# Context keys for two batches in one product of fp32r parts, and another order of the turns

## The chip, the cores and the metric

The kernel runs on one core of a Trainium2 chip. The metric is the device time of one execution in microseconds (us).

## What is computed

A decoder layer over 32 batches of 256 tokens by 256 features: a decayed linear attention block, a causal attention, an attention over 120 context rows per batch, a small feed-forward part and a routed feed-forward network (16 blocks of 64 hidden units, the best 4 kept for each token), with six layer norms. The part that the change touches is the attention over the context:

```python
Q = jnp.einsum('bse,ed->bsd', q_in, WQ)      # q_in: the tokens h, WQ: Wcq
K = jnp.einsum('bse,ed->bsd', k_in, WK)      # k_in: context, WK: Wck
V = jnp.einsum('bse,ed->bsd', v_in, WV)      # v_in: context, WV: Wcv
scores = jnp.einsum('bqd,bkd->bqk', Q, K) / jnp.sqrt(jnp.float32(d))
...
p = jax.nn.softmax(scores, axis=-1)
return jnp.einsum('bqk,bkd->bqd', p, V)
```

## The kernel before

All inputs are fp32. Most products are made of fp32r parts: each operand is split into a rounded part (`_hi`) and the rest (`_lo`), and `split` gives the three products hi·hi, hi·lo and lo·hi, which add up in PSUM. ScalarE (ACT) writes the rounded part when it copies a result out of PSUM, VectorE (DVE) or GpSimd (POOL) the rest. Two products stay plain fp32: the context keys, `N = Mc · context` with `Mc = Wcq · Wck / sqrt(d)` made once as `McT`, and the scores of the context attention, `hT · N_sb` (step `cs`).

The work of a batch is cut into steps with short names (`qkv`, `sc`, `ret`, `out1`, `ctx`, `x1t`, `g`, `v`, `s`, `pt`, `pv`, `zt`, `cs`, `cpt`, `cpv`, `z3t`, `w1`, `x2t`, `lg`, `lt`, `mt`, `h0` to `h3`, `y0`, `y1`, and the norms `ln1` to `ln6`). The kernel runs in turns. In one turn each engine does every one of its steps once, each for another batch: `TURN` is a table written out by hand that gives, for each engine, the order of its steps and their lag, and in turn i a step works on batch i − lag. So up to seven batches are under way at a time, and the table alone sets the order on each engine, which works strictly in that order. Steps wait for each other by counting semaphores. Where a lag and a place both move over the border of a turn (`h1` with lag 4 at the end of the list, or lag 5 at its head), nothing moves in time.

What the steps of the change do: `cx` rounds the context (ACT, `ctx_hi`) and takes the rest (POOL, `ctx_lo`). `ctx` makes the keys of one batch (for each of two row halves c, two fp32 products of 120 columns: 4 in the code, 8 records in the trace, since an fp32 product counts as two there) and the values, six fp32r products of 256 columns, both into the PSUM bank `pV`, which `v` uses too. ACT copies keys and values out (`N_sb`, `Vc_hi`), DVE makes `Vc_lo`. The feed-forward steps `h0` to `h3` are 14 matmuls of 256 columns each (14 for each of the four), `y0` and `y1` 24 each. `x2t`, `pt`, `x1t`, `zt`, `z3t`, `lt` and `mt` are fp32 transposes by the identity. `ln5` is the fifth norm, which `x2t` turns; ACT applies each norm with two instructions (`normed`, line 1023), after POOL has made its scale.

Of the kernel before, what the change touches and what calls it, by code (L numbers as in the profile page):

```python
# [33 lines left out]
    ],  # L34
    "scalar": [
# [4 lines left out]
    ],  # L40
    "vector": [
# [3 lines left out]
    ],  # L45
    "gpsimd": [
        ("ln2", 3), ("x2sum", 4), ("cx", 1), ("y1", 6), ("cpv", 3), ("ln5", 4), ("ln3", 3), ("out1", 1),
        ("pv", 2), ("xs", 0), ("w1", 3), ("ln4", 3),
# [4 lines left out]
def decoder_kernel(nc, x, xT, ctxT, basisT, qcT, kcT, vcT, ocT, decay_logit, out_scale,  # L53
# [18 lines left out]
    with ctx:  # L72
# [25 lines left out]
        McT = sb("McT", [P, KC, E])  # L98
# [19 lines left out]
        def shared(n, t=work):  # L118
# [56 lines left out]
        ctx_hi, ctx_lo = sb("ctx_hi", [P, KC, SC], F32R), sb("ctx_lo", [P, KC, SC], F32R)  # L175
# [57 lines left out]
        REST = {n: i + 1 for i, n in enumerate(("qkv_lo", "o_lo", "o_lo2", "M_lo", "Wcv_lo", "v_lo", "W1_lo", "rw_lo"))}  # L233
# [6 lines left out]
            "xh xl qkv_mm v qk vh vl sc_mm dsc dsch dscl ret_mm ret retl out1_mm x1p ctxh ctxl ctx_mm Vc Vcl x1t_mm x1Th x1Tl "  # L240
# [56 lines left out]
        def _(sp):  # L297
# [51 lines left out]
            def load(b, par):  # L349
                after(sp, s["x1p"], b - 1)  # L350
                sp.dma_start(x_sb[par][:, :, :], x[b].rearrange("(t p) e -> p t e", p=P)).then_inc(s_x[par], 16)
                after(sp, s["xl"], b - 1)
                sp.dma_start(xT_sb[par][:, :, :], xT[b].rearrange("(k p) t -> p k t", p=P)).then_inc(s_xT[par], 16)
                after(sp, s["ctx_mm"], b - 1)
                sp.dma_start(ctx_sb[par][:, :, :], ctxT[b].rearrange("(k p) t -> p k t", p=P)).then_inc(s_ctx[par], 16)
# [27 lines left out]
        def _(pool):  # L383
# [87 lines left out]
            def cx(b, par):  # L471

                after(pool, s["ctxh"], b + 1)
                pool.tensor_tensor(ctx_lo[:, :, :], ctx_sb[par][:, :, :], ctx_hi[:, :, :].bitcast(F32), ALU.subtract)\
                    .then_inc(s["ctxl"], 1)
                if isinstance(b, int) and b in (1, 2):
                    pool.wait_ge(made["rounded"], ROUNDED["w1_hi"])
                    k = 2 - b
                    for part in (slice(FF // 2, FF), slice(0, FF // 2)):
                        pool.tensor_tensor(w1_lo[:, k, part], raw_w1[:, k, part],  # L480
                                           w1_hi[:, k, part].bitcast(F32), ALU.subtract)\
                            .then_inc(made["ffn_rest"], 1)
# [57 lines left out]
        def _(pe):  # L540
# [97 lines left out]
            def ctx_(b, par):  # L638
                spin(b, {0: 8})
                ready(pe, b, ("rounded", ROUNDED["Mc"]), ("rest", REST["Wcv_lo"]))  # L640
                pe.wait_ge(s_ctx[par], loads(b, par))
                after(pe, s["Vl"], b)
                after(pe, s["ctxl"], b + 1)
                for c in range(KC):
                    product(pV[:, SC * c:SC * c + SC],
                            [(McT[:, k, cols(c)], ctx_sb[par][:, k, :]) for k in range(KC)])
                terms = []
                for k in range(KC):
                    terms += split(ctx_hi[:, k, :], ctx_lo[:, k, :], Wcv_hi[:, k, :], Wcv_lo[:, k, :])
                product(pV[0:SC, 256:512], terms).then_inc(s["ctx_mm"], 1)  # L650
# [166 lines left out]
            def output(c):  # L817
# [14 lines left out]
                qkv=qkv, sc=sc, ret=ret_, out1=out1, ctx=ctx_, x1t=x1t, g=g, v=v, s=s_, pt=pt, pv=pv, zt=zt,  # L832
# [13 lines left out]
        def _(act):  # L846
# [15 lines left out]
            def weights():  # L862
# [6 lines left out]
                act.activation(flat(McT), pD[:, :], ACT.Copy, scale=SCALE).then_inc(done, 1)  # L869
# [55 lines left out]

# [120 lines left out]
            def ln6(b, par):  # L1046
# [7 lines left out]
                cx=cx, qkv=qkv, ret=ret_, ctx=ctx_, x1t=x1t, g=g, v=v, s=s_, pt=pt, zt=zt, cs=cs, cpt=cpt,  # L1054
# [3 lines left out]
        def _(dve):  # L1058
# [292 lines left out]
```

## Time and profile before

| | |
|---|---|
| median of 3 runs | 973.45 us (973.42 to 974.73) |
| the profiled execution | 973.48 us |
| its span in the trace | 971.7 us |
| TensorE busy | 96% of the span |
| DVE, POOL, ACT busy | 79%, 68%, 67% |
| granted TensorE clock, mean | 0.993 of full |

The span runs from the first to the last instruction. PE is TensorE's matmul, PEld its weight load. The mean duration of a matmul is not what it costs: they overlap, so that the distance from one start to the next (the step, below) is its price.

### The profile page before, as it was taken

Reading aid. Unit: us, or ns where it says so; the run is one execution under the profiler, and the core shown is the slowest. Engines: PE = TensorE matmul, PEld = TensorE weight load, DVE = VectorE, ACT = ScalarE, POOL = GpSimd, SP = SyncE. Lnnn points to the kernel's source line nnn. Section 1 sums busy time; section 2 is a strip of 40 time slices with the busy share of each in tenths; the row PEclk is TensorE's granted clock in tenths of the full one; section 3 lists DMA queues with packets and bytes.
Section 4 is the critical chain, followed back from the end, with each engine's and each line's share of the span. In section 5 each row is a group of like instructions: output and inputs, shape, how many; then the busy total and the mean of one; then the engine's idle time right before and its main releaser. Section 6 shows DMA issues by size and latency. Waiting matters only on the chain.

```text
span 971.7 us, 23261 instructions
## 1 busy us (share of the span) xinstructions
PE 933.7 (96%) x7692; PEld 915.5 (94%) x7692; DVE 769.3 (79%) x2166; ACT 647.9 (67%) x1648; POOL 662.6 (68%) x1132
## 2 busy tenths in 40 slices
PE   6887999999999999999999999999999999999886
PEld 4776999999999999999999999999999999999786
DVE  3778888888888888888888888888888888887652
ACT  3656777667676766767776667677766767775542
POOL 6378676776677677667677766777677677766651
PEclk9999999999999999999999999999999999999999
DMA  7400000111110011111100111110011111000000
GB/s 178 142 28 28 28 23 18 38 39 40 37 37 26 11 37 37 37 37 37 37 11 27 37 37 37 37 37 22 16 37 37 37 37 37 11 10 3 11 23 23
DMA packets 41253, 34.73 MB, mean 36 GB/s; under 512 B 12632, under 2 KB 40960, under 8 KB 41216
## 3 DMA queue, kind: packets, MB, share of 16 engines
q1 hardware_dynamic: 41216, 34.26, 11.7%
q8 instruction: 20, 0.33, 0.1%
q14 instruction: 17, 0.14, 0.1%
HBM read 25.84 MB, written 8.39 MB: 35 GB/s over the span
## 4 chain that ended last, share of the span: by engine, by line
PE 88%; POOL 4%; DVE 3%; ACT 2%; DMA 1%; issue 1%; SPq 1%; ACTq 0%; POOLq 0%; DVEq 0%
PE pH L827 18%; PE pH L809 18%; PE pV L544 9%; PE pB L544 8%; PE pA L544 7%; PE pC L544 5%; PE pD L544 4%; PE pH L812 3%; PE pB L697 2%; PE pE L544 2%; PE pC L656 1%; PE pE L656 1%; PE pD L656 1%; PE pB L656 1%; PE pB L704 1%
## 5 line engine op out<-in xcount | busy, mean ns | idle before, releaser
L459 POOL TENSOR_TENSOR work<-work,g_row 128x512 f32<-128x512 f32 x96 | 123.7, 1289 | 126.3 <-ACT work L1023 126.3
L1023 ACT ACTIVATE work<-work,small 128x256 f32<-128x256 f32 x320 | 171.1, 595 | 36.5 <-POOL small L456 36.5
L452 POOL TENSOR_TENSOR small<-small,half 128x2 f32<-128x2 f32 x192 | 139.8, 728 | 15.0
L1134 DVE BATCH_NORM_STATS2 st<-work 128x6 f32<-128x256 f32 x384 | 144.6, 419 | 6.6
L809 PE MATMUL pH<-x2T_hi,w_hi 128*128 128x256 f32 x512 | 145.9, 285 | 2.5 <-DVE work L1305 1.5
L827 PE MATMUL pH<-w_hi,hid_hi 128*128 128x256 f32 x512 | 146.5, 286 | 0.0
L827 PE MATMUL pH<-w_hi,hid_lo 128*128 128x256 f32 x512 | 144.9, 283 | 0.0
L809 PE MATMUL pH<-x2T_lo,w_hi 128*128 128x256 f32 x512 | 144.6, 282 | 0.0
L827 PE MATMUL pH<-w_lo,hid_hi 128*128 128x256 f32 x512 | 144.0, 281 | 0.0
L809 PE MATMUL pH<-x2T_hi,w_lo 128*128 128x256 f32 x512 | 143.9, 281 | 0.0
L809 PEld LDWEIGHTS pH<-x2T_hi,w_hi 128*128 128x128 f32 x512 | 96.7, 189 | 3.3 <-issue 3.3
L827 PEld LDWEIGHTS pH<-w_hi,hid_hi 128*128 128x128 f32 x512 | 96.6, 189 | 0.0
L827 PEld LDWEIGHTS pH<-w_lo,hid_hi 128*128 128x128 f32 x512 | 96.6, 189 | 0.0
L809 PEld LDWEIGHTS pH<-x2T_lo,w_hi 128*128 128x128 f32 x512 | 96.5, 188 | 0.0
L809 PEld LDWEIGHTS pH<-x2T_hi,w_lo 128*128 128x128 f32 x512 | 96.3, 188 | 0.0
L461 POOL TENSOR_TENSOR work<-work,be_row 128x512 f32<-128x512 f32 x64 | 92.7, 1449 | 5.0
L827 PEld LDWEIGHTS pH<-w_hi,hid_lo 128*128 128x128 f32 x512 | 96.0, 187 | 0.0
L1296 DVE SCALAR_TENSOR_TENSOR hid_lo<-pH,hid_hi 128x512 fp32r<-128x512 f32 x128 | 86.2, 686 | 7.7 <-ACT hid_hi L1015 6.9
L1015 ACT ACTIVATE hid_hi<-pH 128x512 fp32r<-128x512 f32 x128 | 75.4, 589 | 9.3 <-PE pH L812 8.5
L1023 ACT ACTIVATE x<-work,small 128x256 f32<-128x256 f32 x64 | 35.0, 595 | 66.8 <-POOL small L456 66.8
L812 PE MATMUL pH<-maskT,expand 128*128 128x256 f32 x256 | 74.7, 292 | 0.0
L450 POOL TENSOR_TENSOR small<-mv,eps_xattn 128x2 f32<-128x2 f32 x96 | 18.9, 196 | 76.3 <-DVE mv L1138 76.3
(238 smaller groups left out, 3093.4 us busy)
## 6 DMA issues: line engine op xcount, KB each, us to landing
xT_sb<-in_xT SPq DMA_DIRECT2D x32, 256.0 KB, 3.0
x_sb<-in_x SPq DMA_DIRECT2D x32, 256.0 KB, 2.7
out<-work SPq DMA_DIRECT2D x32, 256.0 KB, 2.3
ctx_sb<-in_ctxT SPq DMA_DIRECT2D x32, 120.0 KB, 2.1
work<-in_w1T SPq DMA_DIRECT2D x1, 1024.0 KB, 8.7
work<-in_w2T SPq DMA_DIRECT2D x1, 1024.0 KB, 11.2
work<-in_basisT SPq DMA_DIRECT2D x1, 256.0 KB, 3.8
work<-in_WqT SPq DMA_DIRECT2D x1, 256.0 KB, 3.8
```

The source lines that it names most:

```text
L452: pool.tensor_tensor(rstd[k][:, :], ve[k][:, :], half[:, :], ALU.pow).then_inc(s_norm[k], 1)
L459: pool.tensor_tensor(zg[:, :, :], z[:, :, :], each(g_row), ALU.mult).then_inc(s_g, 1)
L461: pool.tensor_tensor(out_t[:, :, :], zg[:, :, :], each(be_row), ALU.add).then_inc(s_b, 1)
L544: mm = pe.matmul(out_ap, lhs, rhs, start=(n == 0), stop=(n == len(terms) - 1))
L656: mm = pe.transpose(bank_ap[:, S * k + P * c:S * k + P * c + P], src[:, c, cols(k)], ident[:, :])
L809: pe.matmul(pH[f % 2][:, cols(n, S)], lhs, rhs, start=(m == 0), stop=False)
L812: mm = pe.matmul(pH[f % 2][:, cols(n, S)], expand[:, c, :], maskT[par][:, :], start=False, stop=True)
L827: mm = pe.matmul(pH[0][:, cols(c, E)], lhs, rhs, start=(n == 0), stop=(n == len(terms) - 1))
L1015: act.activation(hid_hi[:, 2 * f:2 * f + 2, :].rearrange("p a b -> p (a b)"), pH[f % 2][:, :], ACT.Relu).then_inc(s_hhi[f], 1)
L1023: a = act.activation(dst[:, c, :], src[:, c, :], ACT.Identity, scale=rstd[k][:, c:c + 1], bias=shift[k][:, c:c + 1])
L1134: t = dve.bn_stats(st[k][:, c, :], src[:, c, :])
L1296: dve.scalar_tensor_tensor(hid_lo[:, pair, :].rearrange("p a b -> p (a b)"), pH[f % 2][:, :], 0.0, hid_hi[:, pair, :].rearrange("p a b -> ...
```

## The change

The keys leave step `ctx` and become a step of their own, `nk`, that does something only in every second turn: for an even batch it makes the keys of that batch and the next one together, in fp32r parts, with 240 columns moving against each weight load (12 matmuls for two batches). `McT` becomes `Mc_hi` and `Mc_lo`, the second by one more DVE instruction at the start. `ctx_hi` and `ctx_lo` have room for two batches. ACT copies the keys of the two batches with two instructions in its own step `nk`. An odd batch's `ctx` now waits until the keys are out of `pV`. The load of a context waits for `ctxl` and no longer for `ctx_mm`. And the order of the turns is another.

```diff
-        McT = sb("McT", [P, KC, E])
+        Mc_hi, Mc_lo = sb("Mc_hi", [P, KC, E], F32R), sb("Mc_lo", [P, KC, E], F32R)
...
-        ctx_hi, ctx_lo = sb("ctx_hi", [P, KC, SC], F32R), sb("ctx_lo", [P, KC, SC], F32R)
+        ctx_hi, ctx_lo = sb("ctx_hi", [P, KC, 2 * SC], F32R), sb("ctx_lo", [P, KC, 2 * SC], F32R)
...
-                after(sp, s["ctx_mm"], b - 1)
+                after(sp, s["ctxl"], b - 1)
...
             def ctx_(b, par):
                 spin(b, {0: 8})
-                ready(pe, b, ("rounded", ROUNDED["Mc"]), ("rest", REST["Wcv_lo"]))
-                pe.wait_ge(s_ctx[par], loads(b, par))
+                ready(pe, b, ("rest", REST["Wcv_lo"]))
                 after(pe, s["Vl"], b)
+                if par == 1:
+                    after(pe, s["N"], b + 1)
                 after(pe, s["ctxl"], b + 1)
+                terms = []
+                slot = slice(par * SC, par * SC + SC)
+                for k in range(KC):
+                    terms += split(ctx_hi[:, k, slot], ctx_lo[:, k, slot], Wcv_hi[:, k, :], Wcv_lo[:, k, :])
+                product(pV[0:SC, 256:512], terms).then_inc(s["ctx_mm"], 1)
+
+            def nk(b, par):
+                if par == 1:
+                    return
+                ready(pe, b, ("rest", REST["Mc_lo"]))
+                after(pe, s["Vl"], b + 1)
+                after(pe, s["ctxl"], b + 2)
                 for c in range(KC):
-                    product(pV[:, SC * c:SC * c + SC],
-                            [(McT[:, k, cols(c)], ctx_sb[par][:, k, :]) for k in range(KC)])
-                terms = []
-                for k in range(KC):
-                    terms += split(ctx_hi[:, k, :], ctx_lo[:, k, :], Wcv_hi[:, k, :], Wcv_lo[:, k, :])
-                product(pV[0:SC, 256:512], terms).then_inc(s["ctx_mm"], 1)
+                    terms = []
+                    for k in range(KC):
+                        terms += split(Mc_hi[:, k, cols(c)], Mc_lo[:, k, cols(c)], ctx_hi[:, k, :], ctx_lo[:, k, :])
+                    product(pV[:, cols(c, 2 * SC)], terms).then_inc(s["N_mm"], 1)
...
             def cs(b, par):
                 after(pe, s["hT"], b + 1)
-                after(pe, s["Vc"], b + 1)
+                after(pe, s["N"], b + 1)
...
             def ctx_(b, par):
 
                 after(act, s["cpv_mm"], b - 1)
                 after(act, s["ctx_mm"], b + 1)
-                act.activation(flat(N_sb[par]), pV[:, 0:KC * SC], ACT.Copy)
                 act.activation(Vc_hi[par][0:SC, :], pV[0:SC, 256:512], ACT.Copy).then_inc(s["Vc"], 1)
+
+            def nk(b, par):
+                if par == 1:
+                    return
+                after(act, s["cs_mm"], b)
+                after(act, s["N_mm"], b + 2)
+                both = pV[:, 0:KC * 2 * SC].rearrange("p (k n) -> p k n", k=KC)
+                for n in range(2):
+                    act.activation(N_sb[n][:, :, :], both[:, :, n * SC:n * SC + SC], ACT.Copy).then_inc(s["N"], 1)
...
+                dve.wait_ge(made["rounded"], ROUNDED["Mc"])
+                dve.scalar_tensor_tensor(flat(Mc_lo), pD[:, :], SCALE, flat(Mc_hi).bitcast(F32), ALU.mult, ALU.subtract)\
+                    .then_inc(made["rest"], 1)
```

Of the table of turns two lines of PE's list, before and after; its moves are shown by the rows below.

```diff
-        ("out1", 1), ("h3", 5), ("pv", 2), ("z3t", 3), ("lg", 4), ("ctx", 1), ("lt", 4), ("w1", 3), ("y0", 5),
+        ("h1", 5), ("ret", 1), ("pt", 2), ("h2", 5), ("x2t", 4), ("out1", 1), ("h3", 5), ("nk", 2), ("z3t", 3),
```

PE in a steady turn of before, from the transposes of `z3t` over `lg` to the keys and values of `ctx`, and `lt` behind them:

```order
L656 MATMUL pD<-ident,work 128x128 x4
L544 MATMUL pE<-x2T_hi,rw_both 128x256
L544 MATMUL pE<-x2T_lo,rw_both 128x256
L544 MATMUL pE<-x2T_hi,rw_both 128x256
L544 MATMUL pE<-x2T_lo,rw_both 128x256
L641 ISA
L544 MATMUL pV<-ctx_sb,McT 128x120 x4
L544 MATMUL pV<-Wcv_hi,ctx_hi 120x256
L544 MATMUL pV<-Wcv_lo,ctx_hi 120x256
L544 MATMUL pV<-Wcv_hi,ctx_lo 120x256
```

PE in a steady turn of the change that has an `nk`: the last three of its twelve matmuls (the nine ahead of them read the same), then `z3t` and the first of `pv`.

```order
L546 MATMUL pV<-ctx_hi,Mc_hi 128x240
L546 MATMUL pV<-ctx_lo,Mc_hi 128x240
L546 MATMUL pV<-ctx_hi,Mc_lo 128x240
L257 REGISTER_ALU
L669 MATMUL pD<-ident,work 128x128 x4
L546 MATMUL pB<-V_hi,prT_hi 128x256
```

The keys have moved from behind `lg` to between `h3` and `z3t`, and `pv`, which stood ahead of `z3t`, stands behind it. The other moves on PE, in words: `v` and then `cpv` now come ahead of `h1` (before: `h1`, `cpv`, `v`); `ret` and `pt` follow `h1` and come ahead of `h2`; `lg` comes after `ctx`, and `lt` between `y0` and `y1`.

ACT in a steady turn of before, from the second hidden step `h1` on (`hid_hi` is the copy of a hidden step, `ret_sums` and `ret_split` are `ret`, `L1023` is a norm, `x_hi` is `xs`):

```order
L1015 ACTIVATE hid_hi<-pH 128x512
L1023 ACTIVATE work<-work,small 128x256 x2
L900 ISA
L902 ACTIVATE x_hi<-xT_sb 128x512
L908 ACTIVATE ret_sums<-pA 128x256
L909 ACTIVATE ret_split<-pA 64x256
L883 ACTIVATE V_hi<-pV 128x512
L883 ACTIVATE x2T_hi<-pE 128x512
L883 ACTIVATE prT_hi<-pB 128x384
```

The same place on ACT in the change, up to the copies of the keys:

```order
L1038 ACTIVATE hid_hi<-pH 128x512
L921 ACTIVATE ret_sums<-pA 128x256
L922 ACTIVATE ret_split<-pA 64x256
L1046 ACTIVATE work<-work,small 128x256 x2
L896 ACTIVATE V_hi<-pV 128x512
L896 ACTIVATE prT_hi<-pB 128x384
L896 ACTIVATE x2T_hi<-pE 128x512
L1046 ACTIVATE work<-work,small 128x256 x2
L1038 ACTIVATE hid_hi<-pH 128x512
L947 ACTIVATE N_sb<-pV 128x240 x2
L896 ACTIVATE z3T_hi<-pD 128x512
```

`ln5` (the first `L1046`) now stands behind the two copies of `ret`, `x_hi` has left this place, `prT_hi` stands ahead of `x2T_hi`, and the copies of the keys stand between `h2` and `z3t`.

## Rows read from the trace of the kernel before

**Rows 1.** Page, part 1; two stretches, with granted clock, DMA share, GB/s last.

```profile
PE 933.7 (96%) x7692; PEld 915.5 (94%) x7692; DVE 769.3 (79%) x2166; ACT 647.9 (67%) x1648; POOL 662.6 (68%) x1132
...
166.00:859.00 693.00, 693.00 (x5864) 690.02 (x5862) 580.34 (x1650) 488.39 (x1251) 491.66 (x837) 1.00 0.10 32
...
64.00:66.00 2.00, 2.00 (x14) 2.00 (x12) 1.00 (x4) 0.68 (x3) 1.35 (x2) 0.62 0.23 74
```

**Rows 2.** Chain that ended last: start, duration; one step (`g`), 15 turns apart.

```profile
437.01 1.44 PE pB L544 x12
...
859.17 1.44 PE pB L544 x12
```

**Rows 3.** Timeline of PE in one steady turn: `ctx`, its keys and the first two matmuls of its values.

```profile
509.26 1.05 PE L544 MATMUL pV<-ctx_sb,McT 128*128 128x120 f32 x8
510.07 0.36 PE L544 MATMUL pV<-Wcv_hi,ctx_hi 128*120 128x256 f32 x1
510.27 0.28 PE L544 MATMUL pV<-Wcv_lo,ctx_hi 128*120 128x256 f32 x1
```

**Rows 4.** Timeline of PE: `y0` from first to `x1t`; two fp32r groups of 128 columns.

```profile
512.38 0.28 PE L827 MATMUL pH<-w_hi,hid_hi 128*128 128x256 f32 x1
...
515.25 0.60 PE L656 MATMUL pB<-ident,x 128*128 128x128 f32 x4
...
525.53 0.33 PE L692 MATMUL pB<-x1T_both,G_lo 128*128 128x128 f32 x2
525.70 0.45 PE L697 MATMUL pB<-x1T_both,G_hi 128*128 128x256 f32 x2
```

**Rows 5.** Timeline of PE: last of `h1`; first of `ret`, `h2`, `x2t`, `out1`, `h3`, `pv`, `z3t`.

```profile
499.97 0.28 PE L812 MATMUL pH<-maskT,expand 128*128 128x256 f32 x1
...
502.22 0.28 PE L623 MATMUL pA<-dsc_hi,v_both 128*128 128x256 f32 x1
...
502.63 0.34 PE L809 MATMUL pH<-x2T_hi,w_hi 128*128 128x256 f32 x1
...
504.36 0.60 PE L656 MATMUL pE<-ident,work 128*128 128x128 f32 x4
...
505.04 0.36 PE L544 MATMUL pA<-ow_hi,ret_sums 128*128 128x256 f32 x1
...
505.61 0.28 PE L809 MATMUL pH<-x2T_hi,w_hi 128*128 128x256 f32 x1
...
507.27 0.29 PE L544 MATMUL pB<-V_hi,prT_hi 128*128 128x256 f32 x1
...
508.35 0.60 PE L656 MATMUL pD<-ident,work 128*128 128x128 f32 x4
```

**Rows 6.** Timeline of ACT in the next turn, from `h1` on; then the key copy.

```profile
529.52 0.59 ACT L1015 ACTIVATE hid_hi<-pH 128x512 fp32r<-128x512 f32 x1
530.00 1.09 ACT L1023 ACTIVATE work<-work,small 128x256 f32<-128x256 f32 x2
530.98 0.62 ACT L902 ACTIVATE x_hi<-xT_sb 128x512 fp32r<-128x512 f32 x1
531.51 0.37 ACT L908 ACTIVATE ret_sums<-pA 128x256 fp32r<-128x256 f32 x1
531.77 0.37 ACT L909 ACTIVATE ret_split<-pA 64x256 fp32r<-64x256 f32 x1
...
514.56 0.35 ACT L923 ACTIVATE N_sb<-pV 128x240 f32<-128x240 f32 x1
```

**Rows 7.** Timeline of DVE at the start: a weight's rest; then `x1T_lo`, in brackets its wait.

```profile
27.28 0.68 DVE L1102 TENSOR_TENSOR Wcv_lo<-work,Wcv_hi 128x512 fp32r<-128x512 f32 x1
...
31.92 0.69 DVE L1128 TENSOR_TENSOR x1T_both<-pB,x1T_both 128x512 fp32r<-128x512 f32 x1 [0.40 <-ACT x1T_both L883]
```

**Rows 8.** Waits of PE over the whole span: total, times, longest (us).

```profile
PE pC L544 <- DVE prcT_lo L1186: 3.4, 2, 2.2
...
PE pE L782 <- ACT logit_T L990: 2.5, 3, 0.8
```

More of the change, by code:

```diff
@@ L30 @@
     "tensor": [
[3 rows of a table removed]
[3 rows of a table added]
+        ("cpv", 2),
     ],
     "scalar": [
[4 rows of a table removed]
[4 rows of a table added]
     ],
     "vector": [
[3 rows of a table removed]
[3 rows of a table added]
     ],
     "gpsimd": [
-        ("ln2", 3), ("x2sum", 4), ("cx", 1), ("y1", 6), ("cpv", 3), ("ln5", 4), ("ln3", 3), ("out1", 1),
-        ("pv", 2), ("xs", 0), ("w1", 3), ("ln4", 3),
+        ("pv", 2), ("xs", 0), ("w1", 3), ("ln4", 3), ("ln2", 2), ("x2sum", 3), ("cx", 0), ("y1", 5), ("cpv", 2),
+        ("ln5", 3), ("ln3", 2), ("out1", 0),
     ],
@@ L232, in decoder_kernel @@
              "w2_hi", "rw_hi"))}
-        REST = {n: i + 1 for i, n in enumerate(("qkv_lo", "o_lo", "o_lo2", "M_lo", "Wcv_lo", "v_lo", "W1_lo", "rw_lo"))}
+        REST = {n: i + 1 for i, n in enumerate(("qkv_lo", "o_lo", "o_lo2", "M_lo", "Mc_lo", "Wcv_lo", "v_lo", "W1_lo", "rw_lo"))}
         FFN_REST = {"w1_lo": 4, "w2_lo": 8}
@@ L239, in decoder_kernel @@
         names = (
-            "xh xl qkv_mm v qk vh vl sc_mm dsc dsch dscl ret_mm ret retl out1_mm x1p ctxh ctxl ctx_mm Vc Vcl x1t_mm x1Th x1Tl "
+            "xh xl qkv_mm v qk vh vl sc_mm dsc dsch dscl ret_mm ret retl out1_mm x1p ctxh ctxl N_mm N ctx_mm Vc Vcl x1t_mm x1Th x1Tl "
             "g_mm G Gl v_mm V Vl s_mm smax ssum pt_mm prT prTl rsum pv_mm asum hg h zt_mm hT cs_mm cmax csm "
@@ L473, in cx @@
                 after(pool, s["ctxh"], b + 1)
-                pool.tensor_tensor(ctx_lo[:, :, :], ctx_sb[par][:, :, :], ctx_hi[:, :, :].bitcast(F32), ALU.subtract)\
-                    .then_inc(s["ctxl"], 1)
+                slot = slice(par * SC, par * SC + SC)
+                pool.tensor_tensor(ctx_lo[:, :, slot], ctx_sb[par][:, :, :], ctx_hi[:, :, slot].bitcast(F32),
+                                   ALU.subtract).then_inc(s["ctxl"], 1)
                 if isinstance(b, int) and b in (1, 2):
@@ L639, in ctx_ @@
                 spin(b, {0: 8})
-                ready(pe, b, ("rounded", ROUNDED["Mc"]), ("rest", REST["Wcv_lo"]))
-                pe.wait_ge(s_ctx[par], loads(b, par))
+                ready(pe, b, ("rest", REST["Wcv_lo"]))
                 after(pe, s["Vl"], b)
+                if par == 1:
+                    after(pe, s["N"], b + 1)
                 after(pe, s["ctxl"], b + 1)
-                for c in range(KC):
-                    product(pV[:, SC * c:SC * c + SC],
-                            [(McT[:, k, cols(c)], ctx_sb[par][:, k, :]) for k in range(KC)])
-                terms = []
-                for k in range(KC):
-                    terms += split(ctx_hi[:, k, :], ctx_lo[:, k, :], Wcv_hi[:, k, :], Wcv_lo[:, k, :])
-                product(pV[0:SC, 256:512], terms).then_inc(s["ctx_mm"], 1)
+                terms = []
+                slot = slice(par * SC, par * SC + SC)
+                for k in range(KC):
[7 more added lines that the diff above has]
+                after(pe, s["ctxl"], b + 2)
+                for c in range(KC):
+                    terms = []
+                    for k in range(KC):
+                        terms += split(Mc_hi[:, k, cols(c)], Mc_lo[:, k, cols(c)], ctx_hi[:, k, :], ctx_lo[:, k, :])
+                    product(pV[:, cols(c, 2 * SC)], terms).then_inc(s["N_mm"], 1)
             def turned(bank_ap, src):
@@ L748, in z3t @@
             def z3t(b, par):
-                ready(pe, b, ("rounded", ROUNDED["Mc"]))
+                ready(pe, b, ("rest", REST["Mc_lo"]))
                 after(pe, s_ln[3], b + 1)
@@ L831, in _ @@
             run(pe, TURN["tensor"], dict(
-                qkv=qkv, sc=sc, ret=ret_, out1=out1, ctx=ctx_, x1t=x1t, g=g, v=v, s=s_, pt=pt, pv=pv, zt=zt,
+                qkv=qkv, sc=sc, ret=ret_, out1=out1, ctx=ctx_, nk=nk, x1t=x1t, g=g, v=v, s=s_, pt=pt, pv=pv, zt=zt,
                 cs=cs, cpt=cpt, cpv=cpv, z3t=z3t, w1=w1, x2t=x2t, lg=lg, lt=lt, mt=mt, h0=hidden(0),
@@ L868, in weights @@
                 act.wait_ge(made["products"], PRODUCTS["Mc"])
-                act.activation(flat(McT), pD[:, :], ACT.Copy, scale=SCALE).then_inc(done, 1)
+                act.activation(flat(Mc_hi), pD[:, :], ACT.Copy, scale=SCALE).then_inc(done, 1)
                 act.wait_ge(loaded["xattn"], 80)
@@ L915, in cx @@
                 act.wait_ge(s_ctx[par], loads(b, par))
-                after(act, s["ctx_mm"], b)
-                act.activation(flat(ctx_hi), flat(ctx_sb[par]), ACT.Copy).then_inc(s["ctxh"], 1)
+                after(act, s["ctx_mm"], b - 1)
+                after(act, s["N_mm"], b - par)
+                act.activation(ctx_hi[:, :, par * SC:par * SC + SC], ctx_sb[par][:, :, :], ACT.Copy)\
+                    .then_inc(s["ctxh"], 1)
             def ctx_(b, par):
@@ L1053, in _ @@
                 xs=xs, vs=vs, sc=sc, ln1=ln1, ln2=ln2, ln3=ln3, ln4=ln4, ln5=ln5, ln6=ln6,
-                cx=cx, qkv=qkv, ret=ret_, ctx=ctx_, x1t=x1t, g=g, v=v, s=s_, pt=pt, zt=zt, cs=cs, cpt=cpt,
+                cx=cx, qkv=qkv, ret=ret_, ctx=ctx_, nk=nk, x1t=x1t, g=g, v=v, s=s_, pt=pt, zt=zt, cs=cs, cpt=cpt,
                 z3t=z3t, x2t=x2t, lt=lt, lg=lg, mt=mt, h0=hidden(0), h1=hidden(1), h2=hidden(2), h3=hidden(3)))
```

18 rows, old and new, of the table TURN are left out of this document.

## The prediction

> **What bounds the kernel now.** I read the page's busy times first, then the busy time by stretches, the chain that ended last, the waits of PE, and the timeline of one steady turn. TensorE is busy 933.7 of 971.7 us, and from 166 to 859 us in all of 693.00 us, while DVE is at 580.34 (84%), POOL and ACT near 70% [rows 1]. A busy PE may still hide small waits, since matmuls overlap. So I take the length of a turn from the chain: the same step `g` starts at 437.01 and, 15 turns later, at 859.17, which makes 28.14 us a turn [rows 2]. Adding up a turn from steps between starts (some 192 fp32r matmuls of 256 columns at 0.12 us and the rest) leaves no more than about 0.2 us of it for waits. The steady part, about 28 turns, is bound by what PE has to issue, and only that is worth anything there; ahead of it and behind it PE waits for others.
>
> The profiled execution took 973.48 us, its span 971.7, so 1.78 us lie around it. That time is within 0.03 us of the median, 973.45. The sum is made against 973.48.
>
> **What the new product costs on PE.** Before: the eight fp32 records of the keys start at 509.26 and the first fp32r matmul behind them at 510.07, 0.81 us. That first matmul then takes a step of 0.20 (to 510.27) where a step in a stream is 0.12: I count its 0.08 to the fp32 group. 0.89 us a turn, 1.78 us for two turns [rows 3].
>
> After: 12 fp32r matmuls of 240 columns for two turns. No row has 240 columns. The nearest are 256 columns, where the 24 matmuls of `y0` take 515.25 − 512.38 = 2.87 us, 0.1196 each, and 128 columns, where two take 525.70 − 525.53 = 0.17, 0.085 each [rows 4]. 240 lies seven eighths of the way from 128 to 256: 0.085 + 0.875 × 0.035 = 0.115, so 12 × 0.115 = 1.38 us. The ends are 12 × 0.085 = 1.02 and 12 × 0.1196 = 1.44. `nk` stands between fp32r work and the fp32 transposes of `z3t`, which it met before too, so I add nothing for a passage between the formats. What is saved for two turns is 1.78 − 1.38 = 0.40 us (0.34 to 0.76), 0.20 a turn.
>
> The Trainium skill ("TensorE: Matmul & The Clock Gate", section "Back-to-back issue gap") gives for a stream of weight loads and matmuls 81 ns at 128 columns and 131 ns at 512. A straight line between them is about 96 ns at 240 columns, my estimate from that page: 12 × 0.096 = 1.15 us, a saving of 0.63 for two turns. The rows have 85 ns at 128 but 120 already at 256, so this trace does not follow that line, and my sum stays with the rows.
>
> **Steady part.** 28 turns hold 14 pairs: 14 × 0.40 = **−5.6 us** (−4.8 to −10.6).
>
> **What the new order costs.** Nothing is added to PE by it; the price could only be waits. Four places get less cover.
>
> (a) `x2t` waits for `ln5` on ACT. Before, from the last matmul of `h1` (499.97) to `x2t` (504.36) PE has 4.4 us of other work, `cpv` and `v` among it. These now come ahead of `h1`, and what is left is `ret` (502.22 to 502.63, 0.41), `pt` (3 transposes; the 7 of `x2t` and `pt` take 505.04 − 504.36 = 0.68, so 0.29) and `h2` (502.63 to 504.36, 1.73), with the 0.12 of the last matmul 2.55 us [rows 5]. In that time: the end of the last matmul (0.28), a signal (about 0.05), `h1`'s copy (step 530.00 − 529.52 = 0.48), then the two copies of `ret`, which ACT now does ahead of `ln5` (0.26 each, and their product is done by then), and `ln5` with 1.09 [rows 6]. Sum 2.42. It fits, with about 0.1 us to spare: I cost it at nothing. If that cover is gone, behind PE's `x2t` stand `out1`, `h3`, `nk` and all else, so every us of it is lost.
>
> (b) `pv` waits for `prT_lo`, which DVE makes behind `x2T_lo`. From the start of `x2t` there are 0.4 of `x2t`, 0.57 of `out1` (505.04 to 505.61), 1.66 of `h3` (to 507.27) and 0.4 of `z3t`, 3.0 us, 1.4 more when `nk` stands there [rows 5]. The chain is four transposes and their drain (0.6), a copy on ACT (0.6 as for `h1` [rows 6]), and two instructions on DVE (0.69 for 512 columns [rows 7], a little less for `prT_lo`): 2.6. Covered.
>
> (c) An odd batch's `ctx` waits for the keys to leave `pV`. Cover: `z3t` 0.4 and `pv` (507.27 to 508.35, 1.08), 1.5 us [rows 5]. Needed: 0.28 + 0.05, two copies of 0.35, of which the first takes a step near 0.26 [rows 6], and 0.05: 1.0. Covered if ACT is free. It is: its steps ahead are `h2`, whose matmuls are over one `h3` (1.66 us) earlier, and `ln3`.
>
> (d) `lt` to `mt` loses `w1` and `y0` and keeps `x1t`, `y1`, `zt`, `qkv`, over 4 us. Between lie two short reductions, two exponentials and the top 4. Covered.
>
> On the other engines: the two key copies are as many as before, `Mc_lo` runs once. A turn without `nk` is 28.14 − 0.89 = 27.25 us, for which DVE has 28.14 × 0.84 = 23.6 us of work: it does not become the bound. The loads of the context go out earlier, which nothing waits for. So the order is worth **0** in the steady part, 0 to +6 as a bound (0.2 us of stall in each of 28 turns, of the size of the margin in (a)).
>
> **Start.** `Mc_lo` adds one DVE instruction of 512 columns (0.69 as `Wcv_lo`; step 0.6) in the chain of weights. Behind it DVE waited 0.40 us for ACT ahead of `x1T_lo`, and about as much for `Vc_hi` just before: it is hidden. It would be +0.6 without that [rows 7]. `ctx` of batch 0 loses 0.89 of PE work, but PE waits for `ln1` behind it anyway. `nk` of batches 0 and 1 now stands ahead of the first `pv` and delays its sums by about 1.4 − 0.9 = 0.5 us in a stretch where the second norm is late. Two pairs of the start save part of their 0.4. I take **+0.3** (−1 to +1.5).
>
> From 64 us on the clock falls to 0.62 of full, half speed (1.2 GHz) for part of the slice, after PE had waited; 14 matmuls started in those 2 us, 11 in the next, where an undisturbed slice holds 19 [rows 1]. It cost some 13 × 0.12 = 1.5 us. Whether the new order has it at the same place I can't tell; this is the ±1.5 of the start.
>
> **End.** PE waited three times 0.8 us for `logit_T` ahead of `lt` [rows 8]. Where `y0` or `pv` now stands between, it goes: about −0.6 and −0.8 (the third is behind `z3t`, where `w1` waits as long for `z3T_lo`). Against it: the 2.2 us wait of `cpv` for `prcT_lo` in the last turns [rows 8] had `h1` done ahead of it; now `h1` comes behind, 1.7 us later, of which I expect 1 us to come back in later waits. **−0.7** (−2 to +1).
>
> **Sum:** 973.48 − 5.6 + 0 + 0.3 − 0.7 = 967.5 us.
>
> **Rivals.**
> A, the forecast (0.58): PE stays without waits, 965.5 to 970.5, likeliest 967.5.
> B, slower (0.10): the margin in (a) isn't there. ACT does `ret` ahead of `ln5`, so any lateness of `ret` pushes `ln5` and with it PE. It decides against the change from 0.21 us a turn on (6.0 / 28). With 0.4 us, as if `h1`'s copy started one ACT instruction later, it is 28 × 0.4 = 11.2, so 978.7. For it: the margin is one tenth of a us, worked out from single rows. Against it: ACT is idle a third of the time, and POOL had the scale of `ln5` ready ahead of ACT [rows 1, 6].
> C, no difference (0.14): the same waits, but half that size (0.2 a turn), or the start and the end lose 4 us together: 972 to 975.
> D, cheaper narrow steps (0.10): the step falls with the columns faster than on my line, to 0.10 us, so 1.20 for two turns, 14 × 0.58 = 8.1 saved: 965.0. The page's line for streams named above speaks for that; the row of 256 columns speaks against it.
> E (0.08): as A, with the dip of the clock near 64 us gone and the end better by a us: 964 to 965.5. The opposite, a second dip, lies in C.
> That the change doesn't do what it says is hardly open: the row of the order has 12 matmuls of 240 columns for 16 fp32 records.
>
> **Range.** 964.0 to 973.0 leaves out B, the upper part of C and the lowest of D. The likeliest case's own is 965.5 to 970.5. About 0.2%, 1.95 us, is what a measurement tells from no change, so below 971.5 is faster: A, D, E and little of C, 0.77; same 0.13; slower 0.10.
>
> **What would show it.** The same step 15 turns apart by 15 × 27.94 = 419.1 us, not 422.2. `pV<-ctx_hi,Mc_hi` and its like 192 records, the twelve in 1.35 to 1.45 us. PE at 100% in the middle, turns alternating between about 27.3 and 28.6. In the timeline no gap ahead of `x2t`, `pv` and an odd `ctx`. Wrong would be: turns that are short by less than 0.15 us in the mean, with `x2t` starting right as `ln5` ends (B), or a twelve that takes 1.2 us (D), or a start that is over 2 us longer.

## The result and the profile after

The changed kernel takes 967.67 us (median of 4 runs, 965.63 to 968.34) against 973.85 for the kernel before in the same comparison (973.42 to 974.73, 4 runs). The ratio is 0.9933, 95% interval 0.9921 to 0.9945: 0.7% faster. The forecast was 967.5, in a range from 964.0 to 973.0.

The profiled execution took 965.63 us, its span 963.9, so it is the fastest of the four. The other three took 967.01 to 968.34 us, at about the same mean granted clock (0.988 to 0.990, the profiled one 0.989); there is no profile of them, so where their extra 1.4 to 2.7 us lie isn't known.

Page of the changed kernel, part 1, and its steady stretch (TensorE, weight loads, DVE, ACT, POOL; they answer to [rows 1]):

```profile
PE 925.5 (96%) x7628; PEld 907.9 (94%) x7628; DVE 771.5 (80%) x2167; ACT 642.3 (67%) x1648; POOL 651.0 (68%) x1132
...
166.00:853.00 687.00, 687.00 (x5825) 683.36 (x5823) 583.05 (x1653) 486.19 (x1259) 483.91 (x839) 1.00 0.10 32
```

PE is still busy in all of the steady part, so what it issues still sets the time there. The chain that ended last has the same step `g` in three turns in a row (as [rows 2]):

```profile
238.34 1.45 PE pB L546 x12
...
266.84 1.45 PE pB L546 x12
...
294.01 1.45 PE pB L546 x12
```

The turns now alternate: 28.50 us with `nk`, 27.17 without it, 27.84 in the mean where it was 28.145. From the first transpose of `mt` (once in each turn) to the 28th, 27 turns later, it was 759.83 us and is 750.96: −8.9. The first one comes 0.6 us later than before (98.71, was 98.10), and from the 28th to the end of the span it is 114.2 us, was 113.8: +0.5. Together −7.8, the difference of the spans.

The twelve new matmuls in the timeline of PE, the first two, the last one and what follows (they answer to [rows 3]):

```profile
530.76 0.27 PE L546 MATMUL pV<-ctx_hi,Mc_hi 128*128 128x240 f32 x1
530.87 0.28 PE L546 MATMUL pV<-ctx_lo,Mc_hi 128*128 128x240 f32 x1
...
531.99 0.28 PE L546 MATMUL pV<-ctx_hi,Mc_lo 128*128 128x240 f32 x1
532.10 0.60 PE L669 MATMUL pD<-ident,work 128*128 128x128 f32 x4
```

12 steps take 1.34 us, 0.112 each. The keys of two batches cost 1.78 us before.

The longest wait of PE over the whole span (total, times, longest; it answers to [rows 8]), and two stretches near the end, where the granted clock is the third number from the right:

```profile
PE pC L546 <- DVE prcT_lo L1212: 3.8, 1, 3.8
```

```profile
905.00:910.00 5.00, 1.21 (x11) 0.97 (x9) 3.18 (x7) 1.43 (x6) 4.74 (x6) 1.00 0.00 0
910.00:915.00 5.00, 5.00 (x30) 5.00 (x31) 3.10 (x9) 1.40 (x3) 3.52 (x11) 0.66 0.00 0
```

The three waits for `logit_T` are gone (2.5 us in all). One wait has grown from 2.2 to 3.8 us, `w1` now waits 0.9 us once for `z3T_lo`, and the waits for `hid_lo` fell from 0.9 to 0.3. From 840 us on all waits of PE together are 8.7 us, where they were 9.5. In the 5 us behind the longest wait the clock is at 0.66, at half speed for most of the stretch: 30 matmuls lie in it, where an undisturbed 5 us hold 42 to 43. The kernel before has its clock at 1.00 from 68 us to its last matmuls.

### The profile page after: what moved, and what is told of

Same layout as the page of the kernel before. It is cut to its first block, busy times and chain, and to the rows that moved or that the text cites. A ratio compares the mean times of both kernels' runs of the same rounds, so it can differ in the third digit from the quotient of the medians.

```text
span 963.9 us, 23139 instructions
## 1 busy us (share of the span) xinstructions
PE 925.5 (96%) x7628; PEld 907.9 (94%) x7628; DVE 771.5 (80%) x2167; ACT 642.3 (67%) x1648; POOL 651.0 (68%) x1132
## 4 chain that ended last, share of the span: by engine, by line
PE 89%; POOL 4%; DVE 3%; ACT 2%; DMA 1%; issue 1%; SPq 0%; ACTq 0%; POOLq 0%; DVEq 0%
PE pH L840 18%; PE pH L822 18%; PE pV L546 9%; PE pB L546 8%; PE pA L546 7%; PE pC L546 5%; PE pD L546 5%; PE pH L825 3%; PE pB L710 2%; PE pE L546 2%; PE pE L669 2%; PE pC L669 2%; PE pD L669 2%; PE pB L669 1%; ACT work L1046 1%; PE pB L717 1%
## 5 line engine op out<-in xcount | busy, mean ns | idle before, releaser
L1046 ACT ACTIVATE work<-work,small 128x256 f32<-128x256 f32 x320 | 174.5, 597 | 60.4 <-POOL small L457 60.3
L822 PE MATMUL pH<-x2T_hi,w_hi 128*128 128x256 f32 x512 | 148.0, 289 | 1.8 <-DVE work L1331 1.5
L988 ACT ACTIVATE work<-pC,be_col,g_col 128x256 f32<-128x256 f32 x64 | 32.6, 560 | 52.2 <-PE pC L669 52.2
```

The source lines that it names most:

```text
L822: pe.matmul(pH[f % 2][:, cols(n, S)], lhs, rhs, start=(m == 0), stop=False)
L1046: a = act.activation(dst[:, c, :], src[:, c, :], ACT.Identity, scale=rstd[k][:, c:c + 1], bias=shift[k][:, c:c + 1])
```

## The experiments

Each kernel was run against the kernel before on the same chip; the ratios are to that one. "Turn" is the mean over the steady part of its profile. Where the time of single steps is given, it is the distance from the first matmul of the step to the first of the next, averaged over the steady turns.

| kernel | median, us | ratio (95%) | turn, us |
|---|---|---|---|
| before | 973.4 to 974.4 | 1 | 28.145 |
| changed | 967.67 | 0.9933 (0.9921 to 0.9945) | 27.844 |
| e1 order only | 973.92 | 1.0005 (0.9993 to 1.0017) | 28.146 |
| e2 product only | 978.89 | 1.0047 (1.0034 to 1.0060) | 28.253 |
| e3 layout only | 972.20 | 0.9983 (0.9974 to 0.9991) | 28.067 |
| e4 `ln5` later | 983.59 | 1.0099 (1.0085 to 1.0114) | 28.333 |
| e5 e2 + `lt` moved | 981.08 | 1.0073 (1.0058 to 1.0087) | 28.353 |
| e6 first room only | 974.03 | 1.0002 (0.9993 to 1.0010) | 28.141 |
| e7 one batch, 120 columns | 987.25 | 1.0130 (1.0112 to 1.0149) | 28.500 |
| e8 `ln5` first | 967.79 | 0.9946 (0.9932 to 0.9961) | 27.922 |
| e9 e5 + `z3t` moved | 976.81 | 1.0032 (1.0020 to 1.0044) | 28.254 |
| e10 changed + end | 963.91 | 0.9889 (0.9874 to 0.9904) | 27.842 |
| e11 room before `hid_hi` | 971.66 | 0.9975 (0.9966 to 0.9984) | 28.055 |
| e12 e9 + `ln6` moved | 964.15 | 0.9896 (0.9879 to 0.9912) | 27.835 |

**e1: the order alone.** `before` with the new table of turns, without `nk`:

```diff
-        ("out1", 1), ("h3", 5), ("pv", 2), ("z3t", 3), ("lg", 4), ("ctx", 1), ("lt", 4), ("w1", 3), ("y0", 5),
+        ("h1", 5), ("ret", 1), ("pt", 2), ("h2", 5), ("x2t", 4), ("out1", 1), ("h3", 5), ("z3t", 3),
+        ("pv", 2), ("ctx", 1), ("lg", 4), ("w1", 3), ("y0", 5), ("lt", 4), ("x1t", 1), ("y1", 5), ("zt", 2),
```

> The kernel before with the new order of the turns, but without the new product: the keys stay in step ctx, plain fp32, one batch at a time. Theory 1 (the product saves 0.20 us a turn as predicted, and something in the new order saves the other 0.10 of the measured 0.30): turns of 28.04 us, all alike, and 2 to 3 us less than before in all. Theory 2 (the other 0.10 comes from where the tiles lie in memory, which the change moves too): turns stay at 28.14, total within 1.5 us of before. Theory 3 (the order alone makes PE wait, and only the shorter product hides it): turns over 28.14.

Turns of 28.146, total the same. By itself the order is worth nothing in sum, neither a gain nor a loss: theories 1 and 3 fall, and 2 is left for the other 0.10 us. The 3.8 us wait of `cpv` near the end is here too (one wait for `prcT_lo`, 3.8 us), while e2 below, the product without the order, has 2.1. So it comes from the order.

**e2: the product alone**, in the order of before:

```diff
-        ("out1", 1), ("h3", 5), ("pv", 2), ("z3t", 3), ("lg", 4), ("ctx", 1), ("lt", 4), ("w1", 3), ("y0", 5),
+        ("out1", 1), ("h3", 5), ("nk", 2), ("pv", 2), ("z3t", 3), ("lg", 4), ("ctx", 1), ("lt", 4), ("w1", 3), ("y0", 5),
...
-        ("ln5", 4), ("xs", 0), ("ret", 1), ("v", 2), ("x2t", 4), ("pt", 2), ("ln6", 6), ("ln3", 3), ("h2", 5),
+        ("ln5", 4), ("xs", 0), ("ret", 1), ("v", 2), ("x2t", 4), ("pt", 2), ("ln6", 6), ("ln3", 3), ("h2", 5), ("nk", 2),
```

> The new product and all that belongs to it, but the order of before, with nk set between h3 and pv on TensorE and between h2 and z3t on ScalarE. Theory 1: turns of 27.94 in the mean, total 5 to 6 us less than before. Theory 2 (layout): turns of 27.84 as in the changed kernel, total 7 us less. Theory 3 (the new order is needed, since an odd ctx waits for the keys to leave PSUM with only pv, z3t and lg between): waits of PE ahead of ctx, turns of 28.1 or more.

The same 1.34 us for the twelve, but the kernel gets slower than before: theory 3 in its outcome. The place is another, though. The timeline of PE shows the last matmul of `ctx`, and then `lt`:

```profile
512.25 0.28 PE L545 MATMUL pV<-Wcv_hi,ctx_lo 128*120 128x256 f32 x1
512.65 0.33 PE L794 MATMUL pE<-ident,logit_T 128*128 128x128 f32 x1
```

From the last matmul of `ctx` to `lt` it is 0.40 us in place of 0.12. PE counts as busy meanwhile, since the matmul ahead is still draining. The waits of the weight loads (PEld) show it (who waited for `logit_T`, total us and times), in every one of the 32 turns, where the kernel before has three:

```profile
PEld pE L794: 12.7, 32
```

So the fp32 keys between `lg` and `ctx` had been the cover of the logits' way over ScalarE.

**e3: the layout alone.** `before` with three unused tiles, so that all others lie where they do in the changed kernel:

```diff
-        McT = sb("McT", [P, KC, E])
+        McT, room = sb("McT", [P, KC, E]), sb("room", [P, KC, E])
...
-        ctx_hi, ctx_lo = sb("ctx_hi", [P, KC, SC], F32R), sb("ctx_lo", [P, KC, SC], F32R)
+        ctx_hi, room_hi = sb("ctx_hi", [P, KC, SC], F32R), sb("room_hi", [P, KC, SC], F32R)
+        ctx_lo, room_lo = sb("ctx_lo", [P, KC, SC], F32R), sb("room_lo", [P, KC, SC], F32R)
```

> The kernel before with three tiles that nothing uses, so that every tile lies where it does in the changed kernel. Nothing else is changed. Theory 1 (the order is what shortens y0 and y1 from 2.87 to 2.84 us each): turns stay at 28.14 and y0 at 2.87. Theory 2 (the addresses do): y0 takes 2.84, turns 28.05, total 2.5 us less than before.

`y0` and `y1` together fall from 5.837 to 5.754 us a turn, the turn to 28.067. 28 turns of 0.078 are 2.2 us; the medians differ by 1.24. In the profile the part behind the 28th `mt` is 1.2 us longer than in the kernel before (114.9 against 113.8), with the clock at 0.66 from 915 to 920 us. The order is that of before, and so is the wait of `cpv` just ahead (2.2 us).

**e6: only the first of these tiles** (the `McT, room` line above).

> The kernel before with only the first of e3's unused tiles (2048 bytes a partition behind McT): w2 and the hidden tiles both move by 2048 bytes. Theory 1 (what matters is where the hidden tiles lie, which the room behind ctx_hi and ctx_lo moves by another 1920): y0 and y1 stay at 5.83 us a turn, turns at 28.14. Theory 2 (the 2048 bytes are enough): 5.75 and 28.07 as in e3.

Nothing changes (`y` 5.836). **e11: one tile of 1920 bytes a partition right ahead of the hidden tiles**, so that of the large tiles only they move (behind them lie only small tiles of the norms):

```diff
+        room = sb("room", [P, 480])
         hid_hi, hid_lo = sb("hid_hi", [P, FC, S], F32R), sb("hid_lo", [P, FC, S], F32R)
```

> The kernel before with one unused tile of 1920 bytes a partition right ahead of hid_hi and hid_lo, so that of the large tiles only these two move. Theory 1 (where the hidden tiles lie sets the step of y0 and y1): y 5.76 us a turn in place of 5.83, turns of 28.07, total 1 to 2 us less than before. Rival (it is where x2T, z3T or the context tiles lie, or a sum of several): y stays at 5.83 and turns at 28.14.

`y` 5.764, turn 28.055. One `y` in the chain that ended last, in the kernel before and then in e11:

```profile
853.59 2.88 PE pH L827 x24
```

```profile
486.01 2.84 PE pH L828 x24
```

So it is the place of `hid_hi` and `hid_lo`, the operands that `y` loads as weights, that shortens its step by 1.5 ns. Which property of the address does it was not tried: moving every tile behind `McT` by 2048 bytes does nothing, moving these two by 1920 does.

**e4: the margin ahead of `x2t`.** The changed kernel with `ln5` one step later on ScalarE:

```diff
-        ("h1", 5), ("ret", 1), ("ln5", 4), ("v", 2), ("pt", 2), ("x2t", 4), ("ln3", 3), ("h2", 5), ("nk", 2),
+        ("h1", 5), ("ret", 1), ("v", 2), ("ln5", 4), ("pt", 2), ("x2t", 4), ("ln3", 3), ("h2", 5), ("nk", 2),
```

> The changed kernel with ln5 one step later on ScalarE, behind the copy V_hi (a step of about 0.5 us). It prices the margin of place (a) of the prediction. If the margin ahead of x2t is 0.1 us as predicted, x2t waits 0.4 us in each of 28 turns, turns get 0.4 us longer, the total about 10 us more than the changed kernel (977 to 979). Rival: the margin is larger than the worked out 0.1, for instance since POOL and ScalarE run earlier against TensorE than in before; then the turns stay at 27.84 and the total at 966 to 969.

The turn grows by 0.489 us, just the step of `V_hi` (0.48), and the total by 16 us. In the steady part PE waits in every turn (who waited for whom from 200 to 850 us, total, times, longest; the rest of each wait hides behind the matmul that drains):

```profile
PE pE L669 <- ACT work L1046: 7.1, 23, 0.3
```

The margin is not 0.1 us but none. The changed kernel's own timeline shows it: the copy of `h1` (in brackets its wait), `ln5`, and `x2t`:

```profile
525.95 0.60 ACT L1038 ACTIVATE hid_hi<-pH 128x512 fp32r<-128x512 f32 x1 [0.98 <-PE pH L825]
...
526.97 1.09 ACT L1046 ACTIVATE work<-work,small 128x256 f32<-128x256 f32 x2
...
528.12 0.65 PE L669 MATMUL pE<-ident,work 128*128 128x128 f32 x4
```

The last matmul of `h1` starts at 525.57, `ln5` ends at 528.06, and `x2t` starts 0.06 us later, at once. The forecast had 2.42 us for this chain under a cover of 2.55. It takes 2.55: the copy starts 0.38 us behind the start of the last matmul, not 0.33, and the 0.06 from the end of `ln5` to `x2t` was missing in the sum.

In e4 the total grows by more than 28 × 0.49 = 13.7, the rest lies at the start (0.8 us) and the end (2.0).

**e8: `ln5` ahead of `ret`**, to give it a margin:

```diff
-        ("h1", 5), ("ret", 1), ("ln5", 4), ("v", 2), ("pt", 2), ("x2t", 4), ("ln3", 3), ("h2", 5), ("nk", 2),
+        ("h1", 5), ("ln5", 4), ("ret", 1), ("v", 2), ("pt", 2), ("x2t", 4), ("ln3", 3), ("h2", 5), ("nk", 2),
...
-        ("cpv", 2), ("ret", 0), ("h1", 4), ("v", 1), ("x2t", 3), ("pt", 1), ("out1", 0), ("z3t", 2),
+        ("cpv", 2), ("h1", 4), ("ret", 0), ("v", 1), ("x2t", 3), ("pt", 1), ("out1", 0), ("z3t", 2),
```

> The changed kernel with ln5 ahead of ret on ScalarE (and h1 ahead of ret on VectorE, to keep its queue moving). If the 0.09 us that the last hidden step ahead of x2t takes longer than an undisturbed one (1.76 against 1.67) is the missing margin of place (a), it goes: turns shorter by 0.05 to 0.09, total 2 us less than the changed kernel. Rival: ret then comes a norm (1 us) later and out1 waits for it, more than is won: turns longer by 0.1 or more, total 970 or more.

The turn is 0.078 us longer, `x2t` takes 0.447 and `out1` 0.581 where they took 0.407 and 0.558. ScalarE works without a break here, so what one step gains the next one loses: the copies of `ret` come later, VectorE ends `ret_split` at 527.48, and `out1`, which reads it, starts at 527.53. The rival was right in kind, though the price is less than the 0.1 us it named. The total is the same as that of the changed kernel, since the first `mt` comes 2.2 us earlier in this profile (96.49). My theory fell: the 1.76 us of the hidden step ahead of `x2t` is no wait, it is the longer step behind the fp32 transposes of `pt`, which moved there.

**e7: one batch for each weight load.** The changed kernel with `nk` in every turn, 120 columns:

```diff
...
                 for c in range(KC):
                     terms = []
                     for k in range(KC):
-                        terms += split(Mc_hi[:, k, cols(c)], Mc_lo[:, k, cols(c)], ctx_hi[:, k, :], ctx_lo[:, k, :])
-                    product(pV[:, cols(c, 2 * SC)], terms).then_inc(s["N_mm"], 1)
+                        terms += split(Mc_hi[:, k, cols(c)], Mc_lo[:, k, cols(c)], ctx_hi[:, k, slot], ctx_lo[:, k, slot])
+                    mm = product(pV[:, cols(c, SC)], terms)
+                mm.then_inc(s["N_mm"], 1)
...
```

The waits go by one batch too, and ScalarE copies one batch's keys a turn.

> The changed kernel with nk in every turn for one batch: 12 matmuls of 120 columns a turn in the same fp32r parts, one key copy a turn. It takes away only the pairing. Theory 1 (a step has a part that does not shrink with the columns, 0.085 us at 128 against 0.111 measured at 240): about 1.0 us a turn against 0.67, turns of 28.2, total 975 to 978, which is slower than the fp32 keys. Theory 2 (the step follows the columns, 0.06 at 120): 0.67 a turn as with pairs, total 967 to 969.

The twelve take 1.29 us a turn. The timeline of PE (first three of them, the last, and `z3t`):

```profile
514.26 0.22 PE L546 MATMUL pV<-ctx_hi,Mc_hi 128*128 128x120 f32 x1
514.32 0.28 PE L546 MATMUL pV<-ctx_lo,Mc_hi 128*128 128x120 f32 x1
514.43 0.27 PE L546 MATMUL pV<-ctx_hi,Mc_lo 128*128 128x120 f32 x1
...
515.43 0.28 PE L546 MATMUL pV<-ctx_hi,Mc_lo 128*128 128x120 f32 x1
515.55 0.62 PE L668 MATMUL pD<-ident,work 128*128 128x128 f32 x4
```

Inside the stream the step is 0.11 us with 120 columns, as with 240. Only the first step is short (0.06). That also explains the 0.085 us that I took for 128 columns from a group of two [rows 4]: it is the mean of such a first step and a full one. The trace of the kernel before had them apart already: the two matmuls of 128 columns in `ret` start at 502.46 and 502.52, and the next one at 502.63. From 240 columns down to 120 the step stays near 0.11 and fewer columns gain nothing, so an fp32r product of 120 columns in three parts costs more than the fp32 one (1.29 against 0.89 us a turn). What pays is the second batch under the same weight load. Theory 1 was right in kind, but its 1.0 us a turn was too low, and so were its turn of 28.2 and its total of 975 to 978: they are 28.50 and 987.25.

**e5, e9 and e12: what of the order is needed.** Starting from e2, one move of the new order after the other. e5 moves `lt` behind `y0`, with the steps of it that ScalarE and VectorE do:

```diff
-        ("out1", 1), ("h3", 5), ("nk", 2), ("pv", 2), ("z3t", 3), ("lg", 4), ("ctx", 1), ("lt", 4), ("w1", 3), ("y0", 5),
+        ("out1", 1), ("h3", 5), ("nk", 2), ("pv", 2), ("z3t", 3), ("lg", 4), ("ctx", 1), ("w1", 3), ("y0", 5), ("lt", 4),
```

> The kernel e2 (new product, order of before), with one move of the new order: lt on TensorE behind y0, and with it lg behind x1t on ScalarE and behind w1 on VectorE, tk behind x1t. Theory 1: in e2 the fp32 keys no longer cover the way of the logits over ScalarE, lt waits 0.27 us more in every turn and w1 behind it, and this move alone takes that back: turns of 27.85 to 27.90, total 966 to 969. Rival: the wait in e2 belongs to ctx (keys leaving PSUM late since ScalarE does ln6 first); then turns stay at 28.2 and the total near 978.

The wait for the logits is gone and the turn is 0.10 longer still. The wait has gone to `w1`, in all 32 turns (waits of PE, whole span; before: none of this kind):

```profile
PE pD L545 <- DVE z3T_lo L1153: 9.7, 32, 0.9
```

Theory and rival both missed: the cause of e2's first wait was right, but a second one stood behind it. `w1` needs `z3T_lo`, which takes a copy on ScalarE and one instruction on VectorE after `z3t`, and without the fp32 keys only `lg` and `ctx` cover that. e9 sets `z3t` ahead of `pv`:

```diff
-        ("out1", 1), ("h3", 5), ("nk", 2), ("pv", 2), ("z3t", 3), ("lg", 4), ("ctx", 1), ("w1", 3), ("y0", 5), ("lt", 4),
+        ("out1", 1), ("h3", 5), ("nk", 2), ("z3t", 3), ("pv", 2), ("lg", 4), ("ctx", 1), ("w1", 3), ("y0", 5), ("lt", 4),
```

> The kernel e5 with one more move of the new order: z3t ahead of pv on TensorE. In e5 w1 waits about 0.24 us a turn for z3T_lo, since between z3t and w1 only lg and ctx are left without the fp32 keys. Theory 1: pv (1.08 us) between them hides it, turns fall from 28.35 to between 27.85 and 28.0, total 970 to 974 (start and end as in e5). Rival: there are further waits behind it, as there were behind lt, and turns stay over 28.2.

The rival held. Turns of 28.52 and 27.99: the one with `nk` is as short as in the changed kernel, the one without it 0.8 us too long. There `z3t` waits for `ln3` (waits of PE, whole span):

```profile
PE pD L668 <- ACT work L1045: 10.8, 16, 1.6
```

ScalarE does `ln6` ahead of `ln3`. e12 sets it behind `h3`:

```diff
-        ("ln5", 4), ("xs", 0), ("ret", 1), ("v", 2), ("x2t", 4), ("pt", 2), ("ln6", 6), ("ln3", 3), ("h2", 5), ("nk", 2),
-        ("z3t", 3), ("lt", 4), ("h3", 5),
+        ("ln5", 4), ("xs", 0), ("ret", 1), ("v", 2), ("x2t", 4), ("pt", 2), ("ln3", 3), ("h2", 5), ("nk", 2),
+        ("z3t", 3), ("lt", 4), ("h3", 5), ("ln6", 6),
```

> The kernel e9 with one more move of the new order: ln6 behind h3 on ScalarE. In e9 z3t waits for ln3 in every second turn, 0.75 us, since ln6 (1 us) stands ahead of ln3 on ScalarE and nk gives no cover in the odd turn. Theory 1: this is the last of the waits that the missing fp32 keys uncover; turns fall from 28.25 to between 27.85 and 27.90 as in the changed kernel, total 965 to 970. Rival: a further wait shows in the odd turns, and they stay over 27.4, total over 971.

Turns of 27.835, total 964.15. Three moves are enough; `v` and `cpv` may stay where they were. `cpv` in the last turns then waits no longer than before (longest 2.1 us, in the changed kernel 3.8), the part behind the 28th `mt` is 112.9 us in place of 114.2, and this version is faster than the changed kernel (ratios 0.9896 and 0.9933 to the kernel before, each in its own comparison, intervals apart). Behind the wait of 2.1 us the clock falls here too:

```profile
910.00:915.00 5.00, 5.00 (x31) 5.00 (x31) 2.88 (x9) 1.56 (x3) 3.98 (x12) 0.66 0.00 0
```

**e10: the end.** The changed kernel, where in the last turns VectorE does `cpt` ahead of `x2sum`:

```diff
+            order = last or order
             for i in range(NB, NB + LAG):
                 turn(i, i % 2)
...
+            late_first = [t for t in TURN["vector"] if t != ("cpt", 2)]
+            late_first.insert(late_first.index(("x2sum", 3)), ("cpt", 2))
+            run(dve, TURN["vector"], last=late_first, steps=dict(
```

> The changed kernel, but in the last turns (from turn 32 on) VectorE does cpt ahead of x2sum. In the changed kernel cpv waits 3.8 us for prcT_lo in the last turns, since VectorE's queue holds x2sum, which waits for GpSimd, ahead of it, and behind that wait the granted clock falls. Theory 1: the wait falls below 1 us and the dip of the clock with it, total 3 to 5 us less than the changed kernel (963 to 965). Rival: PE then waits for the next norm instead, and at most 1 us is won.

From 860 us on PE waits for `prcT_lo` once, 0.9 us in place of 3.8:

```profile
PE pC L547 <- DVE prcT_lo L1213: 0.9, 1, 0.9
```

The granted clock stays at 1.00 from 905 to 930 us. The median is 963.91, 3.8 us under the changed kernel's (ratios 0.9889 and 0.9933 to the kernel before). In the two profiles the part behind the 28th `mt` is 112.2 us in place of 114.2; the start of e10's is 0.9 us longer, the rest of the difference lies between runs. Small waits elsewhere have grown; from 840 us on all waits together are 7.4 us in place of 8.7. The wait and the dip of the clock went together in this one profile, but e12 shows the dip behind a wait of 2.1 us and e3 behind one of 2.2, while the kernel before has a wait of 2.2 us and no dip. So the length of that wait alone doesn't decide whether the clock falls, and what does is not shown.

## Why the prediction was right, and where it was off

**The bound, right.** PE is busy in all of the steady part before and after, and the time followed the sum of what it issues.

**The product, right in size, by a wrong way.** Forecast 1.38 us for the twelve, measured 1.34; saved 0.44 for two turns where 0.40 was forecast, in all 0.21 a turn by the steps of e1 against those of the changed kernel (keys 0.812 to 0.671, `ctx` behind them 0.785 to 0.713). The straight line between 128 and 256 columns was wrong: e7 shows 0.11 us at 120 columns. Its lower end had been read off a group of two, whose first step is short. The result was near because 240 lies close to 256. Rival D (the step falls with the columns) is refuted by the same run. Getting 1.34 from this line was in part luck.

**"The steady part −5.6 us", too small.** Measured −8.9 over 27 turns. The product gives 27 × 0.21 = 5.7, and 0.7 more since 14 of the 27 turns are short ones and 13 long. The layout of the tiles gives 27 × 0.078 = 2.1 (e3, e6, e11). That term was missing in my sum, and with it the steady part was mis-sized. About 0.4 is left over several small steps.

**"The order is worth 0", right as a sum, and incomplete.** e1 confirms the zero. But I asked of each step only whether the new order covers it, and not what the fp32 keys had covered in the old one. They hid the way of the logits and of `z3T_lo`; e2, e5 and e9 show those waits one behind the other, and without three moves of the order the change would have cost 5 us.

**Place (a), priced right, its margin not.** No wait of PE for `ln5` shows in the steady part of the changed kernel, as forecast, but the margin of 0.1 us doesn't exist (e4): the chain takes 2.55 us, not 2.42, all of its cover. That it just fits is luck. Rival B was nearer than its 0.10 says: any half us on ScalarE ahead of `ln5` would have made it true. Places (b), (c) and (d) show no wait.

**Start: +0.3, measured +0.6** to the first `mt`. The parts can't be told from one profile of each: the first `x1t` starts at 30.59 in the kernel before and at 28.13 in the changed one, but at 27.85 in e1 and 30.66 in e12, so this place moves by 2.8 us from one kernel to the next, while the first `mt` lies between 97.7 and 98.7 in the same four profiles. The order of the turns doesn't settle it: e7 and e10 have the changed kernel's order too, and start `x1t` at 31.07 and 30.52. The dip of the clock near 64 us is there again (0.69 from 65 to 70 us, before 0.71), and the changed kernel has one more (0.80 from 30 to 40 us, before 1.00). What causes them stays open.

**End: −0.7, measured +0.5.** The waits for `logit_T` went, as forecast, and the sum of the waits behaved as forecast: 9.5 us from 840 us on before, 8.7 now, −0.8. In it the wait of `cpv` is 1.6 us longer and those for `hid_lo` 0.6 shorter, together the 1 us that I let come back. The step that failed is that the sum had no term for the clock at the end: it was at 0.66 for 5 us, where the kernel before had 1.00. Twelve or thirteen matmuls fewer in that stretch are some 1.5 us, an estimate from the step of 0.12. Without the dip the end would be −1.0. That the longer wait brought the dip is not shown: e10 has neither, but e12 and e3 have the dip behind waits of 2.1 and 2.2 us, and the kernel before has such a wait without it.

So the total came out near by luck as much as by the sum. In the profile the steady part was 3.3 us better than forecast, start and end 1.5 worse; that makes 965.63, 1.9 below the forecast, and the other runs, up to 2.7 us slower than the profiled one, bring the median back to 967.67.

## What to carry to other kernels

Price a matmul at the distance between starts inside a long stream, never from a group of two or three, and check whether fewer columns buy anything before counting on it: here they didn't from 240 down to 120, and only sharing a weight load did. When a chain is said to fit under its cover, add the signal at both ends: 0.05 us at the one end and 0.06 at the other were the whole margin here. Before taking work off the engine that bounds, list what other engines finish under it; each such chain needs other work moved over it, or the gain turns into a wait that a busy time can't show (look at the waits of the weight loads). Look at the last turns of a software pipeline by themselves: steps that cover a wait in the steady part may be missing there.

## What was not expected of the hardware

- Where the operand lies that is loaded as weights changes the step of fp32r matmuls of 256 columns: 5.837 us for 48 of them, 5.764 with `hid_hi` and `hid_lo` 1920 bytes further on. The unused tile made the kernel 0.25% faster (0.9975, 0.9966 to 0.9984).
- The step inside a stream of fp32r matmuls with 128 weight columns is 0.11 us at 120 and at 240 moving columns, 0.12 at 256.
- Near the end, an idle stretch of TensorE of 3.8 us was followed by 5 us at a granted clock of 0.66 (the changed kernel), and so were stretches of 2.1 us (e12) and 2.2 us (e3). In the kernel before, one of 2.2 us was not. With 0.9 us in its place (e10) the clock stayed at 1.00. One profile of each: which idle stretch costs the clock is open.
